# Layer 3's second weights brought in by thirds, and the gather of its second chunk moved

### What does this kernel compute?

```python
# layer 1 (cond: a GRU over time) and layer 2 (cond: a gated linear map): 8 experts, top 2
h = gelu(einsum('bsd,edf->bsef', x, W1) + b1)
all_out = einsum('bsef,efd->bsed', h, W2) + b2
out = sum(take(all_out, top2) * softmax(top2 gates))
...
# layer 3 (cond: h = tanh(x @ Wx + b + h @ Wh) over time): 12 experts, top 3, three routings
dw1, dw2, dw3 = [route(x_flat @ P_w.T @ U.T) for U in (U1, U2, U3)]
h = gelu(sum_e (x @ W1[e].T) * dw1[:, e])
y = sum_e (h @ W2[e].T) * dw2[:, e] + dw3 @ b2
```

### What does the change do?

The load of the first third of layer 3's second weights is moved from the end of layer 1's last chunk to behind its unit 7, and its four turnings (with the rounding and the low parts that follow them) into the slots 152 to 155; the other eight turnings keep the slots from 162 on, which end at 169. To make room, layer 1's second weights are held in two halves, and the tiles lie in another order. Of the loads behind layer 2's last routing, that of l3_bc is put between the second and the third piece of mix, and the pieces are waited for in three groups. The gather of layer 3's second chunk is put behind the last of the six scalings. Two smaller edits: the set that ends with unit 13 is weighed one slot earlier, and the comparisons of the very first routing of layer 1 are spread over two slots.

```diff
-L3_SCORE, L3_DW, W2_SLOT = [C3 + CT // 2 + i for i in (0, 8, 6)]
+L3_SCORE, L3_DW = [C3 + CT // 2 + i for i in (0, 8)]
+W2_SLOTS = [C3 + CT // 2 + i for i in (-4, -3, -2, -1, 6, 7, 8, 9, 10, 11, 12, 13)]
...
             l1_up_lo = sb("l1_up_lo", [P, E, F], F32R, scope=layers)
+            l1_dn_first = sb("l1_dn_first", [P, E // 2, Q, D], scope=layers)
             l1_up_hi = sb("l1_up_hi", [P, E, F], F32R, scope=layers)
-            l1_dn = sb("l1_dn", [P, E, Q, D], scope=layers)
+            l1_dn_last = sb("l1_dn_last", [P, E // 2, Q, D], scope=layers)
...
-            def load_mix(l, c):
+            def load_mix(l, c, pieces=range(E)):
...
-                for place, experts in mix_places(l, c):
-                    sp.dma_start(place.rearrange("p (i n) -> p i n", i=TILES),
-                                 dmix[done - 1, :, at(e, experts), :].rearrange("i e n -> i (e n)").unsqueeze(0)
-                                 .to_broadcast([P, TILES, experts * P])).then_inc(mix_loaded if e else mix_first, 16)
+                for piece, (place, experts) in enumerate(mix_places(l, c)):
+                    if piece in pieces:
+                        sp.dma_start(place.rearrange("p (i n) -> p i n", i=TILES),
+                                     dmix[done - 1, :, at(e, experts), :].rearrange("i e n -> i (e n)").unsqueeze(0)
+                                     .to_broadcast([P, TILES, experts * P])).then_inc(mix_loaded[min(piece, 2)], 16)
                     e += experts
...
-            sp.wait_ge(u_full, AT["A", LU - 1, CHUNKS - 1] + 1)
-            for third in range(E3 // 4):
+            def load_w2(third):
                 for b in range(W2_LOADS):
                     sp.dma_start(w2_raw[at(b * 32, 32), at(third * 4, 4), :, :, :].rearrange("p e j q h -> p (e j) (q h)"),
...
+            sp.wait_ge(u_full, AT["A", 7, CHUNKS - 1] + 1)
+            load_w2(0)
+            sp.wait_ge(u_full, AT["A", LU - 1, CHUNKS - 1] + 1)
+            for third in (1, 2):
+                load_w2(third)
...
             store_spread(0)
             store_mix(1, CHUNKS - 1)
-            load_mix(1, CHUNKS - 1)
+            load_mix(1, CHUNKS - 1, (0, 1))
             load_spread(0)
+            load_mix(1, CHUNKS - 1, (2, 3, 4))
...
-                if 0 <= n - 1 - W2_SLOT < E3:
-                    e = n - 1 - W2_SLOT
+                if n - 1 in W2_SLOTS:
+                    e = W2_SLOTS.index(n - 1)
                     sc.wait_ge(w2_turned, e + 1)
                     nc.scalar.activation(l3_dn[0][:, e, :, :], l3_dn_turned[:, e, :, :], ACT.Copy).then_inc(w2_hi, 1)
...
-                e = n - W2_SLOT
-                if 0 <= e < E3:
+                if n in W2_SLOTS:
+                    e = W2_SLOTS.index(n)
...
-                if 0 <= e - 3 < W2_LATE:
-                    w2_low(e - 3)
+                if n - 3 in W2_SLOTS[:W2_LATE]:
+                    w2_low(W2_SLOTS.index(n - 3))
...
-                if first == 0:
-                    dve.wait_ge(mix_first, 16 * (MIXES.index((l, k)) + 1))
-                if first == 2:
-                    dve.wait_ge(mix_loaded, 16 * mix_loads(l, k))
+                if first <= 4:
+                    dve.wait_ge(mix_loaded[first // 2], 16 * mix_loads(l, k, first // 2))
...
-                    (11, 3, weigh), (11, 4, add_first), (11, 5, add_second), (13, 4, weigh), (13, 4, add_first)]
+                    (11, 3, weigh), (11, 4, add_first), (11, 5, add_second), (13, 3, weigh), (13, 4, add_first)]
...
+                        slow = (l, k) == (0, 0)
                         if back == 1:
-                            rank_compare(score, TILES, E, (cmp_a, cmp_b))
-                        if back == 2:
+                            rank_compare(score, TILES, E, (cmp_a, cmp_b), (0,) if slow else range(3))
+                        if back == 2 and slow:
+                            rank_compare(score, TILES, E, (cmp_a, cmp_b), (1, 2))
+                        if back == 2 + slow:
                             rank_mask_top(TILES, E, (cmp_a, cmp_b))
...
                     l3_scale_first(AHEAD.index(n - 1))
+                if n - 1 == AHEAD[-1]:
+                    dve.wait_ge(weighted_full, E3 // 2)
+                    l3_gather(1)
...
-                if route_next:
-                    l3_gather(c + 1)
+                if route_next and c:
+                    l3_gather(c + 1)
+                if route_next:
                     l3_scores(m0, M[1])
```

More of the change, by code:

```diff
@@ L325, in adaln_ffn_program @@
         l3_weighted = sb("l3_weighted", [P, 2, 512])
-        up, dn = ((l1_up_hi, l1_up_lo), (l2_up_hi, l2_up_lo)), (l1_dn, l2_dn)
+        up = (l1_up_hi, l1_up_lo), (l2_up_hi, l2_up_lo)
         weighted = gated[:, 2:4, :]
@@ L385, in adaln_ffn_program, with mix_loads @@
         MIXES = [(0, 0)] + [m for c in range(1, CHUNKS) for m in ((1, c - 1), (0, c))] + [(1, CHUNKS - 1)]
-        def mix_loads(l, c):
-            return sum(len(mix_places(*m)) - 1 for m in MIXES[:MIXES.index((l, c)) + 1])
+        def mix_loads(l, c, group):
+            done = [len(mix_places(*m)) for m in MIXES[:MIXES.index((l, c)) + 1]]
+            return len(done) if group < 2 else sum(n - 2 for n in done)
         dw1 = nc.dram_tensor("dw1", (CHUNKS, TILES, E3, P), F32, kind="Internal").ap()
@@ L422, in adaln_ffn_program @@
         mix_ready, mix_stored = sem("mix_ready"), sem("mix_stored")
-        mix_first, mix_loaded = sem("mix_first"), sem("mix_loaded")
+        mix_loaded = [sem(f"mix_loaded_{group}") for group in range(3)]
         summed = (sem("l1_summed"), sem("l2_summed"))
@@ L514, in _ @@
                 sp.dma_start(dst, src).then_inc(ld_late, 16)
-            sp.dma_start(l1_dn[:, :, :, :], a["L1_ffn_W2"].rearrange("e (q p) d -> p e q d", p=P)).then_inc(ld_dn[0], 16)
+            for half, t in enumerate((l1_dn_first, l1_dn_last)):
+                sp.dma_start(t[:, :, :, :], a["L1_ffn_W2"].rearrange("e (q p) d -> p e q d", p=P)
+                             [:, at(half * (E // 2), E // 2), :, :]).then_inc(ld_dn[0], 16)
             sp.dma_start(l2_up_raw[:, :, :], a["L2_ffn_w1"].rearrange("e d f -> d e f")).then_inc(ld_up[1], 16)
@@ L536, in load_mix @@
                 e = 0
-                for place, experts in mix_places(l, c):
-                    sp.dma_start(place.rearrange("p (i n) -> p i n", i=TILES),
-                                 dmix[done - 1, :, at(e, experts), :].rearrange("i e n -> i (e n)").unsqueeze(0)
-                                 .to_broadcast([P, TILES, experts * P])).then_inc(mix_loaded if e else mix_first, 16)
-                    e += experts
-            for m in MIXES[:-1]:
-                store_mix(*m)
-                load_mix(*m)
-            sp.wait_ge(u_full, AT["A", LU - 1, CHUNKS - 1] + 1)
-            for third in range(E3 // 4):
+                for piece, (place, experts) in enumerate(mix_places(l, c)):
[3 more added lines that the diff above has]
+                                     .to_broadcast([P, TILES, experts * P])).then_inc(mix_loaded[min(piece, 2)], 16)
+                    e += experts
+            def load_w2(third):
                 for b in range(W2_LOADS):
@@ L551, in _ @@
                                  [:, at(third * 16, 16), at(b * P, P)]).then_inc(ld_w2[third], 16)
+            for m in MIXES[:-1]:
+                store_mix(*m)
+                load_mix(*m)
+            sp.wait_ge(u_full, AT["A", 7, CHUNKS - 1] + 1)
[3 more added lines that the diff above has]
+                load_w2(third)
             def store_spread(c):
@@ L1723, in down_layer @@
                 if (i, k) == (0, 0):
-                    pe.wait_ge(ld_dn[stream == "B"], 16)
+                    pe.wait_ge(ld_dn[stream == "B"], 32 - 16 * (stream == "B"))
+                e = i // 2
+                w = l2_dn[:, e, :, :] if stream == "B" else (l1_dn_first, l1_dn_last)[e // 4][:, e % 4, :, :]
                 for h in range(2):
                     q = 2 * (i % 2) + h
-                    last = mm(Y[j % 2][:, cols], dn[stream == "B"][:, i // 2, q, :], gated[:, n % 4, at(h * N, N)], q == 0, q == Q - 1)
+                    last = mm(Y[j % 2][:, cols], w[:, q, :], gated[:, n % 4, at(h * N, N)], q == 0, q == Q - 1)
                 if i in SET_ENDS:
```

### What did one profiled run look like?

One profiled execution on the slowest core, in us unless ns is written; L12 is line 12 of the kernel. 1 busy time (PEld: TensorE's weight loads), 2 busy tenths in 40 slices (PEclk: granted clock), 3 DMA queues, 4 the chain that ended last, 5 costly groups with the idle time before them and its releaser, 6 DMA issues.

```text
span 602.2 us, 11420 instructions
## 1 busy us (share of the span) xinstructions
PE 583.9 (97%) x3978; PEld 537.7 (89%) x3978; DVE 356.5 (59%) x1199; ACT 287.7 (48%) x955; POOL 117.2 (19%) x340
## 2 busy tenths in 40 slices
PE   8899999999999999999999999999889999999996
PEld 8789888889999999989999899999789899898995
DVE  4965666765464455465554664179885763775414
ACT  3375645645655456454555556657633323312210
POOL 3334122112111111111111110000211221312410
PEclk9999999999999999999999999999999999999999
DMA  8999700002002020010100012092303003002000
GB/s 245 316 312 138 72 3 2 2 2 72 1 1 72 2 71 2 2 52 20 51 22 2 2 71 71 4 195 70 119 1 106 5 4 107 5 6 106 9 1 9
DMA packets 55281, 35.43 MB, mean 59 GB/s; under 512 B 29960, under 2 KB 48952, under 8 KB 54712
## 3 DMA queue, kind: packets, MB, share of 16 engines
q1 hardware_dynamic: 53200, 34.23, 23.6%
q10 hardware_dynamic: 2024, 0.48, 0.4%
HBM read 34.06 MB, written 0.64 MB: 58 GB/s over the span
## 4 chain that ended last, share of the span: by engine, by line
PE 82%; DVE 11%; issue 2%; ACT 2%; DMA 2%; SPq 1%; POOL 0%; DVEq 0%; POOLq 0%
PE Y L1556 33%; PE U L1556 31%; PE HH L1556 7%; PE ZR L1556 7%; PE M L1556 3%; DVE acc_a L942 2%; DMA l_bc<-dw 1%; DVE x L934 1%; DVE cmp_a L934 1%; DVE product L934 1%; DVE l_weighted L934 1%; DVE l_dn_turned L1224 1%; DVE cmp_b L934 1%; DVE rh L942 0%; SPq L538 0%
## 5 line engine op out<-in xcount | busy, mean ns | idle before, releaser
L1556 PE MATMUL Y<-gated,l_dn 128*128 128x256 f32 x512 | 140.7, 397 | 2.2 <-DVE product L934 2.1
L776 ACT ACTIVATE gated<-U,b1T 128x256 f32<-128x256 f32 x256 | 106.4, 471 | 0.0
L1556 PEld LDWEIGHTS Y<-gated,l_dn 128*128 128x128 f32 x512 | 87.8, 191 | 9.7 <-issue 2.4
L1556 PE MATMUL U<-l_x_hi,l_up_hi 128*128 128x256 f32 x256 | 83.3, 325 | 1.0 <-ACT gated L776 1.0
L758 ACT ACTIVATE h<-ZR,rnn_b 128x8 f32<-128x8 f32 x128 | 34.2, 267 | 82.3 <-PE ZR L1556 80.3
L661 POOL TENSOR_SCALAR zh<-zr_s 128x8 f32<-128x8 f32 x128 | 26.3, 206 | 238.9 <-ACT zr_s L750 238.9
L1556 PE MATMUL U<-l_x_lo,l_up_hi 128*128 128x256 f32 x256 | 72.0, 281 | 0.0
L1556 PE MATMUL U<-l_x_hi,l_up_lo 128*128 128x256 f32 x256 | 71.7, 280 | 0.0
L1028 DVE TENSOR_TENSOR_SCAN h_gru<-blend,cand_keep 128x16 f32<-128x16 f32 x128 | 24.9, 195 | 77.9 <-ACT cand_keep L754 76.9
L754 ACT ACTIVATE cand_keep<-HH 128x8 f32<-128x8 f32 x128 | 22.8, 178 | 93.0 <-PE HH L1556 93.0
L1556 PE MATMUL U<-scaled_hi,l_up_hi 128*128 128x256 f32 x192 | 57.5, 300 | 0.0
(11 more groups left out here) (273 smaller groups left out, 1238.0 us busy)
## 6 DMA issues: line engine op xcount, KB each, us to landing
l_bc<-dw SPq DMA_DIRECT2D x4, 1536.0 KB, 6.3
stage<-L_ffn_W_dram SPq DMA_DIRECT2D x4, 768.0 KB, 14.9
w_raw<-L_ffn_W_dram SPq DMA_DIRECT2D x12, 256.0 KB, 8.2
l_bc<-dmix SPq DMA_DIRECT2D x9, 256.0 KB, 3.8
l_bc<-dmix SPq DMA_DIRECT2D x3, 768.0 KB, 5.3
l_up_raw<-L_ffn_W_dram SPq DMA_DIRECT2D x1, 2048.0 KB, 11.6
l_up_raw<-L_ffn_w_dram SPq DMA_DIRECT2D x1, 2048.0 KB, 16.7
l_weighted<-dmix SPq DMA_DIRECT2D x3, 512.0 KB, 4.9
```

The source lines that it names most:

```text
L776: last = nc.scalar.activation(gated[:, n % 4, h * N:(h + 1) * N], U[n % 2][:, h * N:(h + 1) * N], ACT.Gelu, bias=b1T[:, col:col + 1])
L1556: return nc.tensor.matmul(out, lhsT, rhs, start=start, stop=stop, skip_group_check=shared)
```

### What were the times without the change?

| what | value |
|---|---|
| time, median of 3 runs | 604.59 us (604.38 to 604.94) |
| the profiled execution: time / span | 604.25 us / 602.2 us |
| PE busy | 583.9 us (97%) |
| DVE busy | 356.5 us (59%) |
| ACT busy | 287.7 us (48%) |
| the chain that ended last, by engine | PE 82%, DVE 11%, issue 2%, ACT 2%, DMA 2%, SPq 1% |
| granted clock of TensorE | 0.999 of full speed |

### Did it help?

Run time went down by 0.80%.

The changed kernel takes 599.36 us (median of 5 runs, 599.04 to 599.97), the kernel before 604.59 us: a ratio of 0.9920 (95% interval 0.9909 to 0.9931), about 5 us faster. The profiled execution took 599.04 us with a span of 597.3 us, 4.9 us less than before.

What follows compares the result with a forecast made beforehand. TensorE is busy 97% of the span, so only its waits can be won; VectorE runs late at the layer 2 to 3 border. 2.1 + 0.9 + 0.7 - 0.3 = 3.4 us off 604.6 gives 601.2 us, range 600.0 to 603.1.

Steps and rivals of the forecast that it cites:

- gelu, two stops: Layer 2 to 3 border: TensorE's 1.0 us wait in two pieces for the gelu mostly returns, counted as 0.7 us.
- weighing, with the slower products behind it: Layer 2 to 3 border: TensorE's 2.1 us wait for the weighing (product) should go, counted as 2.1 us.
- gather: Layer 2 to 3 border: moved ahead of the last additions, l_in is ready when TensorE asks, returning 0.9 us.
- the moved third's work beside layer 1's end: VectorE mostly idles there; only the last low part, 0.65 us, adds about 0.3 us to TensorE's wait for layer 2's split.
- two small edits: Weighing unit 13's set a slot earlier and spreading the first routing's comparisons: counted as nothing.
- 5.4 us of turnings and low parts: Ahead of the weighing: four turnings of 0.71 us and four low parts of 0.65 us leave VectorE's work.
- l3_bc comes earlier: Its load, for which VectorE stood idle 2.40 us, goes ahead of three pieces of mix, helping remove the weighing's wait.
- ScalarE loses its late roundings: Layer 2 to 3 border: four roundings leave ScalarE's work, which should return most of the gelu's 1.0 us.

### Why the kernel became faster by more than predicted

The prediction was 601.2 us (600.0 to 603.1), a gain of 3.4 us; measured were 599.36 us, a gain of 5.2 us. The direction and the place were right; the size was outside the range, and two of the reasons given were wrong.

**The main cause.** At the border from layer 2 to layer 3 TensorE ran behind VectorE, and VectorE waited for the load of l3_bc and had too much behind it. The change shortened both: the load is issued 1.75 us earlier, VectorE has its data at 426.13 us in place of 428.59, and three turnings of 0.71 us that stood behind that landing are no longer there. TensorE's stops for the gelu and the gather go, that for the weighing shrinks from 2.05 to 0.22 us, and it arrives at layer 3's second routing 4.83 us earlier (439.81 us for 444.64), of a span shortened by 4.9 us. Only 0.09 us of that lead existed at 402 us. With the load order and the turnings both put back the kernel took 603.39 us, 0.9985 of the time before, against 0.9920 for the whole change. With the gather alone put back it took 601.04 us, and TensorE's stop for it cost 1.4 us.

**Load order and moved turnings cover for each other.** With the load order alone undone the kernel ran at 0.9938 of the time before, with the thirds alone put back at 0.9948, with both undone at 0.9985, against 0.9920 with both made. With one of them undone the gelu's waits stay away, and of the weighing's 2.05 us only 0.6 and 1.2 us come back. Undone together, the weighing's wait returns in full and one of the gelu's two. By start times they cost 0.7 and 0.75 us alone and about 2.8 us together, where a further 1.3 us for a fall of TensorE's clock in that execution is taken off. So what one brings depends on whether the other is there. This rests on the waits and the start times of one execution each. The measured times alone do not settle it: 0.18% and 0.28% against 0.65%, each with an uncertainty of 0.14 to 0.19%. And in the execution with the load order undone the load came in 0.7 us faster than in the kernel before, while the gelu was done only 0.1 us before TensorE needed it, so that stop stayed away narrowly.

**The step that failed: the terms of the sum.** The prediction took the prices from the column of idle time: 2.1 us for the weighing, 0.9 for the gather, 0.7 of the 1.0 us for the gelu, less 0.3 for the split of layer 2's input, and it put the two small edits at nothing without a reason. These are the terms by start times:

| term | predicted | by start times |
|---|---|---|
| gelu, two stops | +0.7 | +1.5 (0.69 + 0.83) |
| weighing, with the slower products behind it | +2.1 | +2.2 (1.82 + 0.38) |
| gather | +0.9 | +1.1 (1.02 + 0.10) |
| the moved third's work beside layer 1's end | -0.3 | -0.6 |
| two small edits | 0 | +0.45 |
| start-up of the two profiled executions | - | +0.25 |
| sum | 3.4 | 4.9 |

The gelu is the largest single miss, 0.8 us too small: stops shown as 0.41 and 0.56 us moved the next product by 0.69 and 0.83 us. Idle time is counted from the modelled end of the last matmul, and the next one of an unstopped stream would have started before that end. The steps come from lines like those above, less the 0.08 to 0.1 us that the instruction behind a stop gives back or adds. The start-up cannot be put down to the change: in the profiled executions of these kernels it ended between 0.27 us before and 0.52 us behind that of the changed kernel.

**The steps that were wrong in kind.** The prediction had the weighing's wait go because 5.4 us of turnings and low parts leave VectorE's work ahead of it, and l3_bc comes earlier. Most of that work, 3.3 us, stood ahead of the landing of l3_bc, where VectorE idles 2.4 us in both kernels; it bought nothing there. With the turnings and low parts put back late, VectorE came to the first scaling as early against TensorE's work as in the changed kernel. What counted were the turnings behind the landing: from there to the weighing it takes 8.3 us with them, 6.2 us without them when the load comes late, and 7.3 us in the changed kernel, where an early landing meets a wait of 1.24 us for GpSimd.

The prediction also had the gelu's stops go because ScalarE loses its late roundings. With all the roundings put back late and the load kept early, neither stop came. In the kernel before ScalarE idled 1.64 us for the first scaling, which waited for l3_bc, and the gelu of the first stop stood behind that scaling's rounding. So the late landing made this stop; with the load order alone put back it stayed away too, by the 0.1 us named above.

**The cost was twice the forecast.** The prediction allowed 0.3 us for the moved work beside layer 1's end. The last of the four low parts (400.44 us, 0.69 us) stands right ahead of the split of layer 2's input, as foreseen, and TensorE's wait for that split grew by 0.25 us. Another 0.38 us went in three small steps of 0.12 to 0.14 us from 390 to 397 us. With the thirds put back, exactly these steps were won back (0.6 us); what makes the three small ones is not shown.

**The small edits were not nothing.** Alone in the kernel before they gave a ratio of 0.9989 (0.9981 to 0.9998), 0.1 to 1.2 us; undone in the changed kernel they cost 0.9 us by start times. The stop of 0.97 us at 131 us, where the first routing's comparisons stood ahead of a GRU step, is in the trace of the kernel before, outside the stretch that the prediction read, and was not priced.

**What stays open.** The changed kernel was not timed on the chips of the experiments, so single effects below half a microsecond rest on traces, one execution each. Of the 2.46 us by which l3_bc lands earlier, 0.7 us are a quicker way from issue to landing. That way took from 8.05 to 8.77 us in the seven traces in which VectorE idled for it, so this part may be chance. Why the small edits give back most of their gain in the slots between was not looked into.

### What carries over to other kernels?

Price a stop of TensorE by how far the next instruction would move up, not by the idle time shown: short stops of 0.4 to 0.6 us cost 0.3 us more than that here. Before you count work as taken off an engine, find the last thing that engine idles for. Here 3.3 us of work ahead of that landing were free, and the three turnings behind it cost 2.1 us with the late landing and 0.9 us with the early one. Look also for a second engine that waits behind the first: the gelu on ScalarE was late because VectorE was. Two remedies for the same wait must be tried one at a time and together, since each alone may bring most of the gain.

### What did the runs show of the hardware?

**The granted clock can fall behind a stop of 2 us.** With the load order and the thirds both undone, TensorE did nothing from 435 to 437 us, after a stretch with one short stop of 0.58 us, and was then granted 0.57 of full speed on average from 437 to 441 us. Taken by half microseconds it reads 0.50, the lower level of 1.2 GHz, from 437.5 to 440.5 us. The kernel before with the two small edits alone shows the same: a stop of 2.06 us, then 0.57 from 437 to 441 us. The profile of the kernel before has the same stop of 2.05 us and no fall:

```profile
437.60:441.00 3.40, 3.18 (x16) 2.60 (x17) 3.33 (x5) 2.94 (x7) 1.53 (x1) 1.00 0.00 0
```

So the same stop can come with the fall and without it. Of 11 runs with both undone, the seven with a mean clock of 0.996 or 0.997 took 603.23 to 604.66 us, and the four at 0.999 or 1.0 took 601.96 to 603.30 us, medians of 603.52 and 602.45 us: about 1 us, near the 1.3 us that the fall cost in the trace. That it is this fall that sets the two groups apart is not shown, as only one of them was traced.

Where the gather is still late, the fall costs little. In the kernel with the two small edits alone it cost 1.3 us as well, but then TensorE's stop for the gather, worth 1.1 us in the kernel before, was not there: the gather was done by the time the slower TensorE asked. The times of the kernel before show no lasting difference either: the runs with a mean clock of 0.997 or less and the others have medians of 604.45 and 604.10 us on one chip, and of 604.07 and 604.46 us on another.

The Trainium skill, "TensorE: Matmul & The Clock Gate", section "HAM oscillation — how this bites in real kernels", says that waits between bursts of matmuls can send the array back to half its clock, so that the next burst starts cold; the trace agrees, with 3.33 us for products that took 1.97 us in the changed kernel. The waits in that section's example are longer, about 3 to 5 us; here one of 2.05 us stood ahead of the fall.

**A VectorE addition waits out a GpSimd subtraction.** The addition at 430.34 us of the changed kernel took 1.51 us; the same form takes 0.42 us in most places. GpSimd's timeline there:

```profile
430.11 2.88 POOL L704 TENSOR_TENSOR scaled_lo<-l_weighted,scaled_hi 128x512 fp32r<-128x512 f32 x2 [0.48 <-ACT scaled_hi L839]
```

The chain puts the first of these two from 430.11 to 431.49 us, and the addition ends at 431.85 us, 0.36 us behind it. The Trainium skill, "SBUF — State Buffer", section "Who interferes with whom", says that the two engines share one pair of ports as an exclusive lock, and that a VectorE instruction with two inputs in SBUF contends with a GpSimd instruction that reads SBUF. The trace agrees: both inputs of the addition (x and product) lie in SBUF, and it ended as if it had begun when GpSimd was done.
